# Scattering each batch's rows into a region per expert, masking attention on GpSimd, and reordering the flows of two phases

**Profile.** The page is one execution under the profiler, slowest core; times in us unless marked ns, Lnnn a source line. Parts: engine busy times, 40 slices in busy tenths (PEclk is TensorE's granted clock), DMA queues, the critical chain, the costliest instruction groups (busy, mean ns, idle before and its releaser), DMA issues. The chain is left out here.

```text
span 1817.5 us, 34523 instructions
## 1 busy us (share of the span) xinstructions
PE 1551.9 (85%) x13070; PEld 851.3 (47%) x13070; DVE 1154.6 (64%) x3222; ACT 893.4 (49%) x1272; POOL 362.4 (20%) x432
## 2 busy tenths in 40 slices
PE   7994989999999999999999958401899967988898
PEld 5451334444444434444343334200787744666776
DVE  3746888888888888888888138400556666211775
ACT  2430456666666666666666714300676734201443
POOL 2471782000000000000000022175111001510011
PEclk9995889999999999999999989655999979999999
DMA  8378442304040130404010045024777600776011
GB/s 301 110 215 207 137 134 77 66 29 86 17 95 5 45 70 29 86 15 93 8 42 15 30 148 205 16 106 94 89 82 78 77 7 2 245 282 231 12 35 47
DMA packets 102197, 166.59 MB, mean 92 GB/s; under 512 B 23596, under 2 KB 72492, under 8 KB 100884
## 3 DMA queue, kind: packets, MB, share of 16 engines
q1 hardware_dynamic: 83124, 113.15, 26.6%
q0 software_dynamic: 16112, 47.59, 8.3%
q10 hardware_dynamic: 2800, 3.64, 0.6%
HBM read 107.76 MB, written 56.47 MB: 90 GB/s over the span
## 5 line engine op out<-in xcount | busy, mean ns | idle before, releaser
L963 ACT ACTIVATE at_pr<-ps 128x1024 f32<-128x1024 f32 (+3 forms) x640 | 542.5, 894 | 296.6 <-PE ps L920 175.9
L999 DVE TENSOR_REDUCE at_mx<-ps 128x1 f32<-128x512 f32 x768 | 483.2, 684 | 87.2 <-PE ps L863 84.1
L920 PE MATMUL ps<-bq,bk 64*128 64x512 f16 (+3 forms) x1280 | 287.1, 346 | 0.0
L996 DVE CUSTOM_DVE_ANT_0 at_seen<-ps,later 128x384 bf16<-128x384 f32 (+3 forms) x512 | 228.4, 487 | 20.6 <-PE ps L863 18.9
L916 PE MATMUL ps<-sqk 64*128 64x512 f16 (+3 forms) x1280 | 215.3, 348 | 0.1
L916 PE MATMUL ps<-at_sqk 64*128 64x512 f16 (+3 forms) x1280 | 207.5, 345 | 0.5 <-ACT at_pr L963 0.2
L863 PE MATMUL ps<-sqk 64*128 64x512 f16 (+3 forms) x640 | 173.8, 375 | 22.7 <-PEq L543 11.4
L863 PE MATMUL ps<-at_sqk 64*128 64x512 f16 (+3 forms) x640 | 157.9, 350 | 1.1 <-DVE at_mx L999 0.7
L898 PE MATMUL ps<-at_pr,at_vl 128*32 128x512 f32 (+3 forms) x1280 | 150.0, 541 | 0.1
L898 PE MATMUL ps<-at_pr,vl 128*32 128x512 f32 (+3 forms) x1280 | 150.0, 541 | 0.0
L863 PEld LDWEIGHTS ps<-sqk 64*128 64x128 f16 x640 | 45.5, 94 | 164.9 <-DVE at_mx L999 89.6
(11 more groups left out here) (277 smaller groups left out, 2351.2 us busy)
## 6 DMA issues: line engine op xcount, KB each, us to landing
mi_tz<-d_z SPq DMA_DIRECT2D x32, 1024.0 KB, 7.1
ex_xr<-d_rows SPq DMA_DIRECT2D x39, 256.0 KB, 8.7
d_rows<-at_nil POOLq DMA_DIRECT2D x31, 322.0 KB
d_va<-st_va SPq DMA_DIRECT2D x8, 1024.0 KB, 4.3
d_o<-at_oc POOLq DMA_DIRECT2D x32, 256.0 KB, 2.4
at_pw<-in_w POOLq DMA_DIRECT2D x24, 256.0 KB, 3.3
d_w<-at_ph POOLq DMA_DIRECT2D x24, 256.0 KB, 2.4
exw<-d_w SPq DMA_DIRECT2D x8, 768.0 KB, 13.5
```

Source lines behind the costliest of these rows:

```text
L920: ins = pe.matmul(ps[:, 2 * f + r, off:CH], g.bk[half[r], b, k], g.bq[half[r], b, q], start=False, stop=t < 0)
L963: act.activation(pr[:, n % 2, f, :, off:CH], ps[:, 2 * f:2 * f + 2, off:CH], ACT.Exp, scale=INV_SCALE).then_inc(exp_done[f], 1)
L996: ins = dve.tensor_tensor_reduce(seen[:, turn, r, 0:n], src, g.later[:, CH - n:CH], 1.0, LOWEST, ALU.add, ALU.max, dst)
L999: ins = dve.tensor_reduce(dst, src, AX.X, ALU.max)
```

**Old kernel.**

- median of 3 runs: 1815.13 us (1814.72 to 1819.74)
- profiled execution: time, span: 1819.15 us, 1817.5 us
- granted TensorE clock, mean of the span: 0.922
- PE busy: 1551.9 us (85%), 13070 instructions
- DVE busy: 1154.6 us (64%)
- ACT busy: 893.4 us (49%)
- POOL busy: 362.4 us (20%)
- DMA moved: 166.59 MB, 102197 packets

**Reference program.**

```python
# layer 0, attention: 16 heads of 16, causal, with a shared rotary score
scores = einsum('bqhd,bkhd->bhqk', q, k) + einsum('bqr,bkr->bqk', q_rope, k_rope)[:, None]
w = softmax(where(causal, -inf, scores / scale), axis=-1)
attn = einsum('bhqk,bkhd->bqhd', w, v)
x = x + ga * (attn @ W_o)
# layer 0, mixture of 8 experts, 2 per token; softmax over the tokens of a batch
logits = einsum('bsd,de->bse', x, gate_w) + gate_b
probs = softmax(logits, axis=1)
vals, idx = top_k(probs, 2)
h = relu(x @ w1[e] + b1[e]); h = relu(h @ w2[e] + b2[e]); y = relu(h @ w3[e] + b3[e])
v = einsum('ebso,bse->eo', y, w_tok)       # one vector per expert, over both batches
out = einsum('bse,eo->bso', ind, v)        # ind: the two chosen experts
# layer 1, mix: softmax of z over the tokens, then a causal Toeplitz product per head
z = softmax(einsum('bse,he->bsh', x, W_A) * SCALING, axis=1)
out = einsum('bhij,bjhd->bihd', roll(z) * tril, v)
```

**Change tried.**

- Attention: the mask matmuls (four of 128 columns per half step on the diagonal) are gone; GpSimd sets the masked part of the exponentials to zero with `affine_select`, and the P.V matmuls of a diagonal step wait for it. GpSimd's other work there (weight splits, stores of the output, fills, sums) is put into an order by unit and chunk. The interleaving schedule no longer reckons with the mask.
- `d_rows` has a region of 4096 rows per expert instead of packed chunks, so batch 0's positions need no counts of batch 1; 33,024 rows instead of 9,984 are filled with zeros.
- Route: picks, counts and positions are made per batch, batch 0's beside batch 1's chunks of the flow; batch 0's rows are scattered in the route phase, batch 1's in the experts phase.
- Experts: the chunk order is given by a start row and an owner per chunk; the first 9 chunks (SURE) lie wholly in batch 0's rows. The row loads of the tenth and later chunks wait for batch 1's scatter. The bias loads move from GpSimd's queue to SyncE's.
- Route and mix flows: layer norm's normalisation comes ahead of `low`, the exponentials and maxima are moved up; in mix the high half of z is made by ScalarE.

In `split(n)`, the weight split loop's body of before is a function. The diff, cut:

```diff
+RG = NB * T
+ROWS = E * RG + CX
+SURE = -(-(2 * T - E * (CX - 1)) // CX)
+GROUP = 8
...
-    INV_STEP = 24
+    INV_STEP = 14
+    SPLITS = {(0, 2): 6, (0, 3): 7, (0, 1): 2, (1, 3): 4, (1, 2): 3, (2, 3): 2}
...
-        ALL = NCK * CX * ROW // P
+        ALL = ROWS * ROW // P
...
+            def fill(n):
+                at = n * NIL
+                end = min(at + NIL, ALL)
+                pool.dma_start(d_fill[:, at:end], nil[:, 0:end - at]).then_inc(filled, 16)
+
+            def store(u, i):
+                grp, b = divmod(u, NB)
+                qc = ORDER[u][i]
+                pool.wait_ge(out_moved, u * NCH + i + 2)
+                pool.dma_start(g.d_o[grp][:, b * T + qc * CH:b * T + (qc + 1) * CH], oc[:, i % 2, :])\
+                    .then_inc(o_stored[i % 2], 16)
+
+            def load_sums(u):
+                for x in range(2):
+                    pool.wait_ge(o_stored[x], 16 * (NCH // 2) * (u + 1))
+                pool.dma_start(sums[:, u % 2, :], sums_of(g, *divmod(u, NB))).then_inc(sums_ld, 16)
+
+            def store_inverses(u):
+                pool.wait_ge(inv_ready, u + 1)
+                pool.dma_start(inverses_of(g, *divmod(u, NB)), inv[:, u % 2, :]).then_inc(inv_st, 16)
+
+            def mask_step(u, n, t):
+                d = u * NS + n
+                cut = slice(t * P, (t + 1) * P)
+                for f in range(2):
+                    pool.wait_ge(exp_done[f], d + 2)
+                    block_ = pr[:, n % 2, f, :, cut]
+                    pool.affine_select(block_, block_, pattern=[[0, 2], [1, P]], compare_op=ALU.is_ge, fill=nought, base=0,
+                                       channel_multiplier=-1).then_inc(masked[f], 1)
+
+            pool.wait_ge(ld[1], loaded(0, 1))
+            fetch(0)
+            n_split = 0
+            nought = pool.to_reg(0.0)
+
             def body(grp, b, last):
+                nonlocal n_split
                 u = index(grp, b)
                 for i, qc in enumerate(ORDER[u]):
-                    pool.wait_ge(out_moved, u * NCH + i + 2)
-                    row = g.d_o[grp] if isinstance(grp, int) else \
-                        g.d_o[bass.ds(grp, 1)].rearrange("g p n -> (g p) n")
-                    pool.dma_start(row[:, b * T + qc * CH:b * T + (qc + 1) * CH], oc[:, i % 2, :])\
-                        .then_inc(o_stored[i % 2], 16)
-                    at = (u * NCH + i) * NIL
-                    end = min(at + NIL, ALL)
-                    pool.dma_start(d_fill[:, at:end], nil[:, 0:end - at]).then_inc(filled, 16)
-                if not last:
-                    for x in range(2):
-                        pool.wait_ge(o_stored[x], 16 * (NCH // 2) * (u + 1))
-                    pool.dma_start(sums[:, u % 2, :], sums_of(g, grp, b)).then_inc(sums_ld, 16)
-                    pool.wait_ge(inv_ready, u + 1)
-                    pool.dma_start(inverses_of(g, grp, b), inv[:, u % 2, :]).then_inc(inv_st, 16)
+                    if qc and (u or i):
+                        store(*divmod(u * NCH + i - 1, NCH))
+                    if i == 0 and u:
+                        load_sums(u - 1)
+                    if i == 1 and u:
+                        store_inverses(u - 1)
+                    if qc:
+                        for x in range(1 + (qc == 3)):
+                            fill(u * NCH + sum(1 + (q == 3) for q in ORDER[u][:i] if q) + x)
+                    for n in range(SPLITS.get((u, qc), 0)):
+                        split(n_split)
+                        n_split += 1
+                    for t in range(TPC):
+                        mask_step(u, ENDS[u][qc] - TPC + 1 + t, t)
+                        if qc == 0 and t == 0:
+                            store(u, i - 1)
+                if last:
+                    store(u, NCH - 1)
...
                 for f in range(2):
-                    pe.wait_ge(exp_done[f], u * NS + n + 2)
+                    if kb >= TPC * qc:
+                        pe.wait_ge(masked[f], u * NT + diagonals(u, n) + 1)
+                    else:
+                        pe.wait_ge(exp_done[f], u * NS + n + 2)
...
-                                        start=False, stop=t < 0)
-                    if t >= 0:
-                        for m in range(2):
-                            for r in range(2):
-                                ins = pe.matmul(ps[:, 2 * f + r, off:off + P], g.ident2[half[r], m, :],
-                                                g.mask2[half[r], m, :], start=False, stop=m == 1)
+                                        start=False, stop=True)
...
+def scatter(pool, g, b, moved, swapped, done):
+
+    weight = g.rows[:, :, C:C + 1].bitcast(F32)
+    for i in range(2):
+        for t in range(b * NT, (b + 1) * NT):
+            j = (t - b * NT) // GROUP
+            if i and t % GROUP == 0:
+                pool.wait_ge(moved[j], 16 * GROUP)
+                pool.tensor_copy(weight[:, t:t + GROUP, :], g.best[1][:, t:t + GROUP].unsqueeze(2)).then_inc(swapped, 1)
+                pool.wait_ge(swapped, j + 1)
+            pool.indirect_dma_start(g.d_rows, bass.IndirectOffsetOnAxis(ap=g.idx[i][:, t:t + 1], axis=0),
+                                    g.rows[:, t, :], None).then_inc(done if i else moved[j], 16)
...
             for n in range(N):
                 pool.wait_ge(o_ld[n % NO], 16 * 2 * KT * (n // NO + 1))
                 pool.tensor_tensor(ou[:, n % NO], ou[:, n % NO], rb[:, n % NO], ALU.mult).then_inc(on_ready, 1)
             pool.wait_ge(w_ready, 2 * N)
             pool.memset(ind3[:, :, :], 0.0).then_inc(set_up, 1)
-            pool.memset(rows[:, :, C:ROW], 0).then_inc(set_up, 1)
-            pool.memset(g.owns[:, :], 0.0).then_inc(set_up, 1)
-            pool.memset(ones[:, :], 1.0).then_inc(set_up, 1)
-            pool.memset(zeros[:, :], 0.0).then_inc(set_up, 1)
-            pool.wait_ge(lo_ready, N)
+            pool.wait_ge(lo_ready, NCH)
+            pool.wait_ge(wt_ready, 1)
             for i in range(2):
                 pool.wait_ge(idx_ready[i], 1)
-                for t in range(TT):
-                    if t % GROUP == 0:
-                        pool.wait_ge(wt_ready, 1 if i == 0 else 2 + t // GROUP)
-                    pool.indirect_dma_start(g.d_rows, bass.IndirectOffsetOnAxis(ap=idx[i][:, t:t + 1], axis=0),
-                                            rows[:, t, :], None).then_inc(moved[t // GROUP] if i == 0 else again, 16)
-            pool.wait_ge(again, 16 * TT)
+            scatter(pool, g, 0, moved, swapped, again)
+            pool.wait_ge(again, 16 * NT)
...
+            def sure_chunks():
+                whole(full[:, :], num[:, 0, :], 0)
+                ch.link(dve.tensor_tensor_scan(cumf[:, :], full[:, :], zeros[:, 0:E], 0.0, ALU.add, ALU.add))
+                ch.link(dve.tensor_tensor(cumf[:, :], full[:, :], cumf[:, :], ALU.subtract))
+                ch.link(dve.tensor_scalar(cumf[:, :], cumf[:, :], float(SURE), 0.0, ALU.add, ALU.max))
+                ch.link(dve.tensor_tensor(many[:, 0, :], cumf[:, :], full[:, :], ALU.min))
+                dve.tensor_copy(origin[:, 0, :], base[:, 0, :])
+                ch.link(dve.scalar_tensor_tensor(origin[:, 1, :], many[:, 0, :], float(CX), base[:, 0, :], ALU.mult, ALU.add))
+
+            def slots():
+                K = slice(0, NCK)
+                ch.link(dve.tensor_tensor(full[:, :], num[:, 0, :], num[:, 1, :], ALU.add))
+                whole(full[:, :], full[:, :], CX - 1)
+                ch.link(dve.tensor_tensor(many[:, 1, :], full[:, :], many[:, 0, :], ALU.subtract))
+                ch.link(dve.tensor_tensor_scan(upto[:, :, :].rearrange("p a e -> p (a e)"), many[:, :, :].rearrange("p a e -> p (a e)"),
+                                               zeros[:, 0:2 * E], 0.0, ALU.add, ALU.add))
+                ch.link(dve.tensor_tensor(begin[:, :, :], upto[:, :, :], many[:, :, :], ALU.subtract))
+                ch.link(dve.tensor_scalar(mask[K], upto[K], lane[K, 0:1], None, ALU.is_gt))
+                ch.link(dve.scalar_tensor_tensor(mask[K], begin[K], lane[K, 0:1], mask[K], ALU.is_le, ALU.mult))
+                ch.link(dve.scalar_tensor_tensor(origin[K], begin[K], -float(CX), origin[K], ALU.mult, ALU.add))
+                ch.link(dve.scalar_tensor_tensor(origin[K], origin[K], lane_rows[K, 0:1], mask[K], ALU.add, ALU.mult))
+                ch.link(dve.tensor_tensor(name[K], name[K], mask[K], ALU.mult))
+                dve.tensor_reduce(slot[K, 1:2], name[K].rearrange("p a e -> p (a e)"), AX.X, ALU.add)
+                ch.link(dve.tensor_reduce(slot[K, 0:1], origin[K].rearrange("p a e -> p (a e)"), AX.X, ALU.add))
+                ch.link(dve.tensor_scalar(idle[K], upto[K, 1, E - 1:E], lane[K, 0:1], float(E * RG), ALU.is_le, ALU.mult))
+                dve.tensor_tensor(slot[K, 0:1], slot[K, 0:1], idle[K], ALU.add).then_inc(slot_ready, 1)
+                ch.link(dve.tensor_tensor(own[:, :], mask[K, 0, :], mask[K, 1, :], ALU.add))
```

(138 more changed lines are left out.)

158 lines of the change are left out of this document (84 added, 74 removed).

**Predicted.** TensorE was taken to pace attention (VectorE close behind) and the experts, with GpSimd's scatter alone between them. 1815 - 55 (scatter, net of give-back) - 25 (mask) - 8 (flows) gave about 1727 us, range 1692 to 1765.

**Outcome.** Change in run time: -3.0%.

The changed kernel takes 1764.26 us (median of 4 runs, 1757.62 to 1768.39) beside 1817.43 us for the kernel before on the same chip: a ratio of 0.9701, 95% interval 0.966 to 0.9742, so some 54 us less. The profiled executions have spans of 1759.8 and 1817.5 us.

A forecast was written before the change was run, and what follows sets the result against it.

The forecast's parts named there:

- the experts' give-back: Experts: the chunk after nine sure ones waits for batch 1's scatter, landing and a load, with little DMA room; 15 us lost.
- the mask: Attention: 1024 short matmuls leave TensorE, worth 27 to 64 us; VectorE's maxima and GpSimd's blocks limit it to net -25 us.
- the reordered flows: Reordered flows and the mix phase's rescaled softmax: an estimated -8 us.
- The scatter hidden: Route to experts: batch 0's scatter runs beside batch 1's flow, phase ends 12 us after the indices; 70 us saved.
- The strongest way to slower: Attention: masks queue behind weight splits and stores, TensorE loses 1.3 us in each of 128 diagonal steps; about 1880 us.

**Why the time came to lie in the range, and which steps of the prediction failed.**

The prediction was 1727 us, range 1692 to 1765, with 0.92 on faster. The kernel became faster, and 1764.26 us lies inside the range by less than 1 us, which is luck rather than precision: the forecast gain was 88 us, and the measured one is 54. The main cause of the measured gain is that the scatter no longer stands between route and experts: TensorE's time from the end of attention to the first expert chunk fell from 215.6 to 146.4 us. Two terms of the sum, the experts' give-back (15 us, measured 27) and the mask (25 us, measured 4.5), were mis-sized by 32 us together; the reordered flows gave 4 us more than forecast.

**The scatter hidden: right in mechanism and size.** The forecast was that 64 indirect DMAs of 0.97 + 0.30 us (81 us; the prediction has 82) stop holding TensorE, that the route phase ends 12 us after its indices, and that 70 us are saved. From the last move of attention's output to the first expert transposes the time fell by 69.2 us. Of these, 62 are the scatter itself: before, the phase ended 83 us after its last indices (1174 to 1257 us), and now 21 us after them (1164 to 1185; 17 us after the chunk table). It is not 12 us, because batch 0's scatter, which takes 42 us, could not start before 1141.7 us. The 104.8 us of waits for rows, which the prediction put down to the first transposes, are a sum over all 39 chunks; the first transposes waited 92.1 us, and now 22.7. All this is read from the two traces; no run took the scatter's split alone.

**The experts' give-back: too small, and for another reason.** The forecast put 15 us on the tenth chunk's wait for batch 1's scatter and on DMA contention. The experts lost 27 us, 8.5 in the first twelve chunks of 256 rows and 18.5 in the other 26 (a chunk is counted from its turn, TensorE's transposes that begin it). Without batch 1's scatter, and without any wait for it, the first twelve chunks took 70.1 us, as against 69.2 with it, so this scatter cost nothing there. What costs in the other 26 is SyncE, which issues the loads one after another and got the bias load, its owner's register load and the start row's register load for each chunk. SyncE's waits in the stretch after the scatter, in the kernel before, the changed kernel, and the changed kernel with the bias loads back on GpSimd (total us, times, longest):

```profile
SPq L1490 <- DMA ex_wb<-d_ws: 74.5, 18, 6.8
```

```profile
SPq L1600 <- DMA ex_wb<-d_ws: 32.8, 13, 4.5
```

```profile
SPq L1604 <- DMA ex_wb<-d_ws: 54.1, 20, 5.6
```

These are stretches of 120, 142 and 124 us with some 25, 26 and 26 chunks. SyncE waits less in the slow case: less its waits (the smaller ones too) it has 1.7, 4.2 and 2.6 us of its own work a chunk. A TensorE chunk without waits takes 4.4 us (turns of the changed kernel at 1218.45, 1222.82, 1227.20, 1231.63 us), so 4.2 us leave SyncE almost no room for its waits for the weights of four chunks before. One round of its queue in the changed kernel (start, duration):

```profile
1348.00 0.54 SPq L1578 DMA_DIRECT2D ex_wb<-d_ws  x1
1349.86 0.33 SPq L1591 DMA_DIRECT2D ex_bias<-in_b  x1
1350.39 0.38 SPq L1597 DMA_DIRECT2D ex_xr<-d_rows  x1
1353.42 0.52 SPq L1600 DMA_DIRECT2D d_ws<-d_rows  x1
1354.04 0.53 SPq L1578 DMA_DIRECT2D ex_wb<-d_ws  x1
```

and in the kernel before:

```profile
1395.10 0.54 SPq L1479 DMA_DIRECT2D ex_wb<-d_ws  x1
1395.68 0.43 SPq L1486 DMA_DIRECT2D ex_xr<-d_rows  x1
1396.16 0.47 SPq L1490 DMA_DIRECT2D d_ws<-d_rows  x1
1396.73 0.54 SPq L1479 DMA_DIRECT2D ex_wb<-d_ws  x1
```

From the issue of one chunk's weights to that of the next row load it is 0.58 us before and 2.39 us after; the 1.32 us between L1578's end and L1591 hold the two register loads, which the rows do not list. With bias and owner loads of the later chunks taken off SyncE, chunks 12 to 38 went from 142.9 to 124.0 us (124.4 before the change) and the kernel's ratio from 0.9701 to 0.9602. Two register loads a chunk alone, added to the kernel before, made it 8 us slower (2 to 14). So SyncE's own work is what slows these chunks; how it divides between register loads, issues and the packets of the bias load is open. Nor is the limit simply own work equal to the period: with the two register loads added SyncE had 2.9 us a chunk (60.2 us of waits in 130 us, some 24 chunks), well under 4.4, and the loop was slower already. SyncE works in order, and what it waits for in one round delays the issues behind it; that this is how the smaller sum costs time is argued, not tested. And the size is not sharp: in a profile of the changed kernel in which only attention was edited (half of the keys left out of its off-diagonal maxima), these 26 chunks took 134.6 us.

The DMA share does not show any of this: 0.75 before, 0.70 after, 0.73 with the bias loads back on GpSimd. The Trainium skill's "DMA: Bandwidth & Descriptors", section Rules for kernel authors, says of spreading DMAs over SyncE, ScalarE and GpSimd that it does not help bandwidth and only saves issue time of a sequencer. The traces agree: with the bias loads on another engine's queue the same bytes went through in 124.0 us instead of 142.9, and it was SyncE's own work of issuing and register loads that fell, from 4.2 to 2.6 us a chunk.

The 8.5 us of the first twelve chunks are not isolated in the same way. They lie in the first four: turn 0 to turn 4 took 27.8 us instead of 16.8. SyncE issued the first three row loads at 1187.3, 1190.8 and 1193.9 us, 3.3 us apart, and at 1257.3, 1258.3 and 1259.5 us, 1.1 us apart, before. In these 28 us TensorE was busy for 15.4 us, against 13.3 in the 17 us before the change, at a granted clock of 0.61 against 0.78, so a lower clock explains some 2 us of the 11 at most; the rest is waiting for rows. Taking the scatter away changed nothing (28.7 us). Taking the early bias loads off SyncE wasn't tried, so the cause here stays open.

**The mask: what is lost again was far too small.** The forecast was 27 to 64 us of TensorE's time (256 half steps, each with four of the mask matmuls, at 0.1 to 0.25 us, which makes 26 at the low end), less what VectorE and GpSimd take back, net 25 us. Attention fell by 4.5 us. TensorE's side came out at the low end. In the kernel before, where TensorE has next to no waits, four mask matmuls put off what follows by 0.11 us:

```profile
1015.26 0.28 PE L925 MATMUL ps<-mask,ident 64*128 64x128 bf16 x4
1015.37 0.60 PE L916 MATMUL ps<-at_sqk 64*128 64x512 f16 x4
```

That would be an estimated 28 us for 256 half steps; the rest of the group's 95.9 busy us was overlap with its neighbours. And nearly all of it was lost again, in a new wait at the last query chunk of each unit. Over the six units between the first and the last the first three query chunks took 93.6 us instead of 97.0 on average, 20 us less in all, and the last one took 12.4 us instead of 9.2, 19 us more. In the last unit, which has no next one whose maxima it must make, the gain stayed, if a small one: it took 95.3 us with mask matmuls, 93.9 with GpSimd's masks and 92.6 with no mask at all, 1.4 and 2.7 us less. The unit that ends at 527 us shows the wait (its last chunk took 11.9 us). TensorE's timeline there (start, duration, idle before and its releaser):

```profile
519.72 0.64 PE L939 MATMUL ps<-at_pr,vl 128*32 128x256 f32 x8
520.29 0.23 PE L901 MATMUL ps<-at_sqk 64*128 64x128 f16 x2
520.72 0.82 PE L901 MATMUL ps<-at_sqk 64*128 64x512 f16 x3 [0.20 <-DVE at_mx L1035]
521.89 0.39 PE L901 MATMUL ps<-at_sqk 64*128 64x512 f16 x1 [0.36 <-DVE at_mx L1035]
522.49 0.23 PE L901 MATMUL ps<-at_sqk 64*128 64x128 f16 x1 [0.21 <-DVE at_mx L1035]
523.09 0.23 PE L901 MATMUL ps<-at_sqk 64*128 64x128 f16 x1 [0.37 <-DVE at_mx L1035]
523.19 0.39 PE L957 MATMUL ps<-at_sqk 64*128 64x512 f16 x2
```

ScalarE there:

```profile
525.03 1.94 ACT L999 ACTIVATE at_pr<-ps 128x1024 f32<-128x1024 f32 x2 [4.77 <-PE ps L961]
```

From 520.3 to 523.2 us TensorE has only maxima (L901), most of them held up by VectorE (L1035); the next unit's scores (L957) begin at 523.19, and ScalarE stands for 4.77 us. These scores need the maxima of their first chunk, turned, scaled and carried back by DMA. VectorE's part of that, and the same in the kernel before:

```profile
517.40 0.30 DVE L1046 TENSOR_SCALAR at_mr<-ps 16x128 f16<-16x128 f32 x1 [0.85 <-PE ps L912]
```

```profile
412.38 0.30 DVE L1010 TENSOR_SCALAR at_mr<-ps 16x128 f16<-16x128 f32 x1 [0.57 <-PE ps L874]
```

Against the move of the chunk just done (515.00 and 412.89 us) the scaled maxima now come 2.4 us after it, and came 0.5 us ahead of it before: TensorE has run ahead by what it saved, and VectorE has not. At the ends of three such units (417, 734 and 946 us) TensorE's granted clock fell to its lower level (1.2 GHz) for 3.4 us (a mean of 0.66 from 416 to 421 us), which it never did between 241 and 1050 us before the change. With the off-diagonal maxima taken over half of their keys in both kernels, so that VectorE had room, the last chunk took 7.8 us in the changed kernel and 7.9 in the kernel before, and attention 862.6 and 874.2 us: relieving VectorE raises the gain from 4.5 to 11.5 us. It does not bring back all of the 28, as TensorE then stands in other waits (7.0 us between 400 and 800 us, 0.8 in the kernel before). The halving also changes the static schedule that fixes where the maxima stand in TensorE's stream of instructions; another placing of the same maxima was not tried, so VectorE's speed and this order are not told apart. That GpSimd's masks are not the cause was shown by leaving every mask out: attention stayed at 887.5 us. GpSimd's price per block was forecast at 0.5 us and is 406 ns. The Trainium skill's "GPSIMD Engine Reference", section Elementwise — side-by-side cycle accounting, gives about 1.8 cycles at 1.2 GHz for an element in the best case, a tight loop; for 256 elements that would be an estimated 384 ns. The measured 406 ns lie 6% above it.

**The strongest way to slower: did not happen.** It had masks queue behind weight splits and stores. TensorE's P.V matmuls, which need the masked exponentials, waited 1.6 us in all for GpSimd's masks.

**The reordered flows: right in direction, too small.** The forecast was 8 us for all of them. From the last expert turn to the first Toeplitz matmul the time fell by 12.4 us; in the route phase the time from the last move of attention's output to the finished chunk table is 124.1 us, against 125.6 to the start of the scatter before the change, although picks and positions are now made once per batch. No run took one of the reorderings alone.

**What to carry to other kernels.**

A sequencer that issues loads for several engines has a budget per round: before a load or a register load is moved onto it, take its own time per round (the stretch less its waits) and hold it against the period of the compute engine. Here 1.7 us became 4.2 beside a period of 4.4, and the DMA share showed nothing; 2.9 us cost some time already in another run (8 us of the whole kernel), so keep well below the period. When short matmuls leave an engine that runs beside a second one at 84% busy, size them by the distance between the starts around them (0.11 us for four), not by the busy time of their group (95.9 us, where 28 were to be had), and look for a place where the first engine needs the second one's result: there the gain can be lost again, here 19 us of 20. A scatter that only one engine issues is worth splitting by its inputs, so that it runs beside two phases: the 83 us between the last indices and the experts phase became 21.

**What the runs showed of the hardware.**

A register load on SyncE costs about 0.57 us (two of them widened a gap from 0.04 to 1.17 us), a little more than the 0.33 to 0.54 us that issuing a DMA mostly takes there. The same 3 KB bias load counts as 144 packets from SyncE and as 32 from GpSimd: with 27 of them moved from SyncE to GpSimd, the hardware queue went from 88740 to 84852 packets and the software queue from 16816 to 17680. A scatter of 32 indirect DMAs of 128 rows (1186 to 1228 us) raised the DMA share between 1186 and 1250 us from 0.71 to 0.83 without delaying the first twelve expert chunks (69.2 us with it, 70.1 without).
